# Moving splitting, normalising, weighting and bias additions from VectorE to GpSimd and ScalarE in an attention and expert kernel

## The diff under test

- The high and middle parts of q and k, cast by VectorE and ScalarE before, are cast by GpSimd, which makes the whole split (8 operations for each row). VectorE still evicts, biases and rotates q and k in one operation.
- The normalisation of the attention output (`onorm`) and the weighting of the expert's output (`ys`) go to GpSimd. ScalarE copies y out of PSUM, in two halves, each behind a task of its own (`y0`, `y1`).
- v is evicted by ScalarE as a plain copy. Its bias goes, as `bv @ Wout + bout`, into one row (`bout_bv`) which GpSimd adds to the attention output.
- In the first phase GpSimd normalises x; `xb` is gone, and the output is filled with x by one DMA from DRAM to DRAM.
- The product with v comes two steps behind the exponentials, at j == 1, with a third buffer of exponentials; before, one step behind, at j == 2.
- GpSimd no longer waits behind each of the four indirect stores of an expert; `idx_now` is gone; some DMAs are issued in another order; three loops of the first phase are unrolled.

```diff
-TASK_AT = {1: "q", 2: "k", 3: "v", 4: "c0", 5: "xe", 6: "gate0", 7: "value0", 9: "o", 10: "gate1", 11: "value1",
-           12: "c1", 14: "y"}
+TASK_AT = {1: "q", 2: "k", 3: "v", 4: "c0", 5: "xe", 6: "gate0", 7: "value0", 9: "gate1", 10: "value1", 11: "o",
+           12: "c1", 13: "y0", 14: "y1"}
...
-        probsT = sb("probsT", [P, 8, S])
+        probsT = sb("probsT", [P, 12, S])
...
@@ sync @@
-                sp.dma_start(out_rows[bass.ds(b * S, S), :].rearrange("(t p) d -> p t d", p=P), xb[:, par]
-                             ).then_inc(xb_out[par], DMA)
...
             store_parts(0)
+            sp.dma_start(out_rows, rows).then_inc(out_in, DMA)
             phase1(first_rows, 8)
...
@@ tensor @@
-                        if j == 2 and step:
-                            times_v((step - 1) // 16, (step - 1) % 16 // 4, (step - 1) % 4)
+                        if j == 1 and step >= 2:
+                            times_v((step - 2) // 16, (step - 2) % 16 // 4, (step - 2) % 4)
...
@@ scalar @@
-            def middle_part(b, n):
-                act.wait_ge(sub_done, 4 * b + n + 1)
-                nc.scalar.copy(split[:, n, 1, :], rest[:, n]).then_inc(middle_done, 1)
+            def save_v(no, b, par):
+                act.wait_ge(misc_done, no + 1)
+                after(act, pv_done, 16 * (b - 1))
+                nc.scalar.copy(v_ones[:, par, :, :, 0:HD], misc.rearrange("p (k h d) -> p k h d", k=KB, h=HEADS)
+                               ).then_inc(misc_free, 1)
...
+                elif name[0] == "y":
+                    act.wait_ge(misc_done, no + 1)
+                    after(act, ys_made, b)
+                    t = 2 * int(name[1])
+                    nc.scalar.copy(y_raw[:, t:t + 2, :].rearrange("p t d -> p (t d)"), misc[:, t * P:(t + 2) * P]
+                                   ).then_inc(misc_free, 1)
...
@@ vector @@
-                nc.vector.tensor_copy(split[:, n, 0, :], full[:, n]).then_inc(high_done, 1)
...
-            def save_v(no, b, par):
...
-            def normalise(b):
...
-            def layer_norm(b, par, u):
...
-                elif name == "y":
-                    dve.wait_ge(misc_done, no + 1)
-                    after(dve, added, DMA * 5 * b)
-                    nc.vector.tensor_tensor(
-                        ys[:], misc.rearrange("p (t d) -> p t d", t=T),
-                        w_all[:, b * T:(b + 1) * T].rearrange("p (t a) -> p t a", a=1).broadcast_to([P, T, D]),
-                        ALU.mult).then_inc(misc_free, 1)
...
@@ gpsimd @@
+            def split_qk(b, first=0, end=SPLIT_STEPS):
+                for at in range(first, end):
+                    k, n = divmod(at, 2)
+                    k += 1
+                    high, middle, low = (split[:, n, part, :] for part in range(3))
...
+                    if k == 1:
+                        after(pool, split_out, 6 * DMA * b)
+                        op = nc.gpsimd.tensor_copy(high, full[:, n])
+                    elif k == 2:
+                        op = nc.gpsimd.tensor_tensor(rest[:, n], full[:, n], high, ALU.subtract)
+                    elif k == 3:
+                        op = nc.gpsimd.tensor_copy(middle, rest[:, n])
+                    else:
+                        op = nc.gpsimd.tensor_tensor(low, rest[:, n], middle, ALU.subtract)
+                    op.then_inc(split_step, 1)
...
             gather(0)
             for b in range(B):
-                if b + 2 < B:
-                    four_subtractions(b + 2)
                 if b > 0:
-                    pool.wait_ge(misc_free, TASK_NO[b - 1, "y"] + 1)
                     add_expert(b - 1)
-                    pool.wait_ge(misc_free, TASK_NO[b, "o"] + 1)
-                    add_attention(b - 1)
                 if b + 1 < B:
                     if b > 0:
                         pool.wait_ge(misc_done, TASK_NO[b - 1, "xe"] + 1)
                     gather(b + 1)
+                if b + 2 < B:
+                    split_qk(b + 2)
+                if b > 0:
+                    normalise(b - 1)
+                    add_attention(b - 1, TASK_NO[b, "o"])
```

More of the change, by code:

```diff
@@ L59, in v_task, with qk_task @@
     return TASK_NO[(None, "v") if b == 0 else (b - 1, "v")]
+def qk_task(b, n):
+    return TASK_NO[(None, ("q", "k")[n] + "1" * b) if b < 2 else (b - 2, "qk"[n])]
 def head(g, j):
@@ L124, in attention_and_experts @@
         bqk = sb("bqk", [P, 2])
-        bv_all = sb("bv_all", [P, D])
+        bv = sb("bv", [P, 1])
+        bv_wide = sb("bv_wide", [P, P])
         bout_all = sb("bout_all", [P, D])
-        xb = sb("xb", [P, 2, T, D])
+        bout_bv = sb("bout_bv", [P, D])
         xT = sb("xT", [P, 4, S])
@@ L176, in attention_and_experts @@
         att = sb("att", [P, T, D])
+        att_sum = sb("att_sum", [P, T, D])
         w12 = sb("w12", [P, 2, 2, FF])
@@ L185, in attention_and_experts @@
         hT = sb("hT", [P, NF, S])
+        y_raw = sb("y_raw", [P, T, D])
         ys = sb("ys", [P, T, D])
@@ L249, in attention_and_experts @@
         th_made = sem("th_made")
+        ys_made = sem("ys_made")
+        att_summed = sem("att_summed")
         gathered = [sem("gathered0"), sem("gathered1")]
@@ L287, in attention_and_experts @@
         block = ctx.enter_context(nc.Block())
-        N_CONSTS, N_WEIGHTS = 4, 3
+        N_CONSTS, N_WEIGHTS = 4, 4
         @block.sync
@@ L366, in _ @@
             set_one_rows()
-            with sp.Fori(0, 2) as i:
-                phase1(first_rows, 4 * i)
+            phase1(first_rows, 0)
+            phase1(first_rows, 4)
             store_parts(0)
+            sp.dma_start(out_rows, rows).then_inc(out_in, DMA)
             phase1(first_rows, 8)
@@ L465, in _ @@
                 if b > 0:
+                    store_rden(b - 1, 1 - par)
                     spread_rden(b - 1, 1 - par)
                 if b + 2 < B:
+                    store_parts(b + 2)
                     fill_stacks(b + 2)
                 store_oT(b, par, 1)
-                store_oT(b, par, 2)
                 if b + 1 < B:
                     move_cmax(2 * b + 2, TASK_NO[b, "c1"])
+                store_oT(b, par, 2)
             store_oT(B - 1, 1, 3)
@@ L579, in first_rows @@
                     pe.wait_ge(weights_in, DMA * N_WEIGHTS)
-                    pe.wait_ge(wqk_made, 2)
+                    pe.wait_ge(wqk_made, 3)
                     for n in range(2):
-                        last = nc.tensor.matmul(misc[:, n:n + 1], bqk_row[0:1, n, :], one[0:1, 0:1], start=True,
-                                                stop=True)
-                    last.then_inc(misc_done, 1)
+                        nc.tensor.matmul(misc[:, n:n + 1], bqk_row[0:1, n, :], one[0:1, 0:1], start=True, stop=True)
+                    nc.tensor.matmul(misc[:, P:P + D], bv_wide[:], wo[:], start=True, stop=True
+                                     ).then_inc(misc_done, 1)
                     pe.wait_ge(xT_kept, 1)
@@ L593, in _ @@
             phase1(first_rows)
-            phase1(route_body, 4)
-            with pe.Fori(2, B // 4) as i:
+            for i in range(1, B // 4):
                 phase1(route_body, 4 * i)
@@ L639, in task @@
                                      ).then_inc(misc_done, 1)
-                elif name == "y":
+                elif name[0] == "y":
                     start_task(no)
-                    for t in range(T):
+                    for t in range(2 * int(name[1]), 2 * int(name[1]) + 2):
                         for f in range(NF):
@@ L683, in route_body @@
             def route_body(b, par, u):
-                if is_row(b, 5) or is_row(b, 6):
-                    middle_part(0, b - 5)
+                if is_row(b, 5):
+                    save_v(3, 0, 0)
                 act.wait_ge(xT_done, b + 1)
@@ L701, in _ @@
             phase1(route_body)
-            phase1(route_body, 4)
-            with act.Fori(2, B // 4) as i:
+            for i in range(1, B // 4):
                 phase1(route_body, 4 * i)
@@ L734, in save_oT, with save_att @@
                 nc.scalar.copy(oT[:, g % 2], psum[:, PV, :]).then_inc(oT_made, 1)
+            def save_att(no, b):
+                act.wait_ge(misc_done, no + 1)
+                after(act, att_summed, b)
+                nc.scalar.copy(att[:].rearrange("p t d -> p (t d)"), misc).then_inc(misc_free, 1)
             def task(b, s):
@@ L746, in task @@
                     nc.scalar.copy(xe[:], misc).then_inc(misc_free, 1)
+                elif name == "v":
+                    save_v(no, b + 1, (b + 1) % 2)
                 elif name == "o":
-                    act.wait_ge(misc_done, no + 1)
-                    after(act, added, DMA * 5 * (b - 1))
-                    nc.scalar.copy(att[:].rearrange("p t d -> p (t d)"), misc).then_inc(misc_free, 1)
+                    save_att(no, b - 1)
                 elif name[0] == "g":
@@ L768, in _ @@
                             task(b, s - 1)
[L769 to L772, removed]
```

(103 more changed lines are left out.)

76 lines of the change are left out of this document (22 added, 54 removed).

## The program it belongs to

```python
xn = layernorm(x)                                   # no scale, no shift
q, k, v = split_heads(xn @ Wqkv + bqkv)             # 16 heads of 8
q, k = q * emb + rotate_half(q) * emb, k * emb + rotate_half(k) * emb
att = softmax(q @ k.T / sqrt(8)) @ v                # per head, 512 x 512
att = att @ Wout + bout
probs = softmax(silu(xn @ rw1) @ rw2, over tokens)  # 16 experts
weight, token = top_k(probs, 32); weight = weight / (weight.sum() + 1e-9)
e = xn[token]
y = (silu(e @ w1) * (e @ w2)) @ w3 * weight
out = x + att + scatter_add(y at token)
```

## Where the time went without the edit

| what | before |
|---|---|
| time, median of 3 | 996.71 us |
| profiled execution: its time, its span | 996.78 us, 994.9 us |
| busy share of TensorE, VectorE, ScalarE, GpSimd | 85%, 84%, 66%, 30% |
| mean granted TensorE clock | 0.948 of full speed |
| first phase and routing, about | 0 to 150 us |
| main phase, about | 150 to 965 us, 51.6 us for each row |
| chain that ended last, by engine | VectorE 41%, TensorE 38%, ScalarE 9%, issue 5%, DMA 4% |

### Profiler output for the unedited kernel

One profiled execution on the slowest core, in us unless ns is written; L12 is line 12 of the kernel. 1 busy time (PEld: TensorE's weight loads), 2 busy tenths in 40 slices (PEclk: granted clock), 3 DMA queues, 4 the chain that ended last, 5 costly groups with the idle time before them and its releaser, 6 DMA issues.

```text
span 994.9 us, 15074 instructions
## 1 busy us (share of the span) xinstructions
PE 847.4 (85%) x5032; PEld 253.3 (25%) x5032; DVE 833.2 (84%) x1568; ACT 656.5 (66%) x1274; POOL 303.4 (30%) x268
## 2 busy tenths in 40 slices
PE   5664849999999999999999999999999999999880
PEld 2211102222323232322222222222322232323220
DVE  6977788999888888888889898989898989898510
ACT  2233006777777777777777777777777777787870
POOL 4542105022423232332333232323332333232212
PEclk9888558999999999999999999999999999999995
DMA  6698512446363626363727273636454454622212
GB/s 198 180 298 217 155 36 86 74 109 103 111 112 87 132 66 149 64 159 57 164 49 172 36 169 53 163 59 144 79 138 85 108 102 105 104 54 38 41 21 45
DMA packets 108245, 107.53 MB, mean 108 GB/s; under 512 B 18685, under 2 KB 93054, under 8 KB 105086
## 3 DMA queue, kind: packets, MB, share of 16 engines
q1 hardware_dynamic: 87946, 93.47, 37.1%
q0 software_dynamic: 19712, 12.59, 10.6%
q10 hardware_dynamic: 512, 0.53, 0.3%
HBM read 54.11 MB, written 51.90 MB: 107 GB/s over the span
## 4 chain that ended last, share of the span: by engine, by line
DVE 41%; PE 38%; ACT 9%; issue 5%; DMA 4%; SPq 2%; POOL 0%; DVEq 0%; ACTq 0%; POOLq 0%
DVE mx L853 29%; PE psum L563 11%; PE psum L538 11%; ACT probsT L765 5%; PE psum L638 4%; PE psum L644 3%; DVE gated L974 2%; PE psum L516 2%; PE psum L571 2%; DVE hT L978 2%; ACT th L753 2%; DVE probsT L815 2%; PE psum L521 2%; PE psum L551 2%; DMA logits_dram<-lg 1%
## 5 line engine op out<-in xcount | busy, mean ns | idle before, releaser
L765 ACT ACTIVATE probsT<-psum 128x512 f32<-128x512 f32 x1024 | 564.6, 605 | 199.3 <-PE psum L551 195.8
L853 DVE TENSOR_REDUCE mx<-psum 128x1 f32<-128x512 f32 x1024 | 638.8, 679 | 63.5 <-PE psum L538 61.1
L538 PE MATMUL psum<-k_stack,q_stack 48*128 48x512 bf16 x1024 | 359.5, 396 | 53.4 <-DVE mx L853 35.2
L551 PE MATMUL psum<-q_stack,k_stack 50*128 50x512 bf16 x1024 | 344.3, 386 | 1.5 <-ACT probsT L765 1.3
L563 PE MATMUL psum<-probsT,v_ones 128*32 128x512 f32 x2048 | 273.6, 606 | 2.9 <-ACT probsT L765 0.7
L538 PEld LDWEIGHTS psum<-k_stack,q_stack 48*128 48x128 bf16 x1024 | 87.2, 93 | 471.8 <-DVE mx L853 447.7
L1058 POOL DMA_INDIRECT out_dram<-ys,idx_now x64 | 100.6, 1572 | 248.3 <-DMA out_dram<-ys,idx_now 226.3
L1035 POOL TENSOR_TENSOR rest<-full,split 128x512 f32<-128x512 f32 x32 | 36.9, 1154 | 210.1 <-DVE split L838 210.1
L551 PEld LDWEIGHTS psum<-q_stack,k_stack 50*128 50x128 bf16 x1024 | 85.1, 93 | 17.8 <-ACT probsT L765 16.3
L638 PE MATMUL psum<-xe,w 128*128 128x512 f32 x128 | 72.0, 645 | 6.0 <-DVE gated L974 6.0
L1052 POOL DMA_INDIRECT xg<-xn_rows,idx_now x64 | 63.6, 994 | 19.3 <-issue 14.6
(11 more groups left out here) (87 smaller groups left out, 499.5 us busy)
## 6 DMA issues: line engine op xcount, KB each, us to landing
stack_dram<-split SPq DMA_DIRECT2D x32, 384.0 KB
q_stack<-stack_dram SPq DMA_DIRECT2D x32, 384.0 KB, 6.8
k_stack<-stack_dram SPq DMA_DIRECT2D x32, 384.0 KB, 9.7
stack_dram<-split SPq DMA_DIRECT2D x32, 256.0 KB
o_dram<-oT SPq DMA_DIRECT2D x256, 18.0 KB
probsT<-in_L_attn_x_dram SPq DMA_DIRECT2D x16, 256.0 KB, 3.6
xn_rows<-probsT SPq DMA_DIRECT2D x16, 256.0 KB, 2.9
out_dram<-xb SPq DMA_DIRECT2D x16, 256.0 KB, 3.3
```

Source lines behind the costliest of these rows:

```text
L538: nc.tensor.matmul(psum[:, SM[n % 3], :], q_stack[rows, b % SLOTS, a, m * P:(m + 1) * P], k_stack[rows, b % SLOTS, a, :], start=True, stop ...
L551: nc.tensor.matmul(psum[:, ST[m % 3], :], k_stack[rows, b % SLOTS, a, i * P:(i + 1) * P], q_stack[rows, b % SLOTS, a, :], start=True, stop ...
L765: nc.scalar.activation(probsT[:, 4 * (s % 2) + j, :], psum[:, ST[m % 3], :], ACT.Exp, scale=SCALE).then_inc(exp_done, 1)
L853: nc.vector.tensor_reduce(mx[:, chunk % 2, at:at + 1], psum[:, SM[n % 3], :], AX_X, ALU.max).then_inc(max_done, 1)
```

## Measured

The kernel now needs 4.3% less time.

The kernel takes 953.86 us (median of 4 runs, 953.51 to 954.62) against 997.32 us before in the same comparison; the ratio is 0.9565, with a 95% interval of 0.9548 to 0.9581.

A forecast was written before the change was run, and what follows sets the result against it. The prediction took the main phase, with VectorE and TensorE taking turns, to decide (about 815 of 997 us). It summed 997 - 42 (2.8 us over 15 rows) + 1 (tail) to about 955 us, range 938 to 976 us.

The forecast's parts named there:

- main term: Main phase: the whole change shortens each row by 2.8 us, 42 us over 15 rows.
- VectorE sheds 2.9 us of work a row, and most of that shortens the row: Main phase: VectorE loses two casts, normalisation, weighting and v's eviction, 2.9 us a row; 2.8 us a row taken overall.
- y in two halves is bridged better: Main phase: TensorE's 1.98 us y task, cut in two, is bridged better by three buffers of maxima; no separate size.
- ScalarE sheds two casts of about 0.51 us: Main phase: ScalarE loses two casts of about 0.51 us, one of them standing on the chain.
- ScalarE and GpSimd have room: Main phase: ScalarE has 12 us free in 50; GpSimd roughly doubles to 30 to 35 us a row and should fit.
- TensorE, with 47.6 us of work in a row, allows at most 4 us: Main phase: TensorE, busy 47.6 of 51.6 us with unchanged work, limits the gain to 4 us a row.
- The first phase counts nothing: First phase: VectorE sheds normalising, but GpSimd takes it and the copy comes in one piece; no gain or loss counted.
- way to the other side: Main phase: GpSimd slows maxima, 0.08 us on half of 1024, 41 us; first-phase stall 4 us; about 1001 us; slower 0.07.
- The tail gains one addition, 1 to 2 us: Tail: one added GpSimd addition lengthens it by 1 to 2 us.

## Review

### Why the prediction was right in time and direction, and wrong in its main term

The main cause of the 43 us is the new schedule of TensorE, not VectorE's lighter load. With the schedule alone put into the kernel before (the product with v two steps behind its exponentials and earlier in the step, y in two halves, the output projection two tasks later), and every cast, eviction and product on its old engine, the kernel took 961.66 us instead of 995.28 us, ratio 0.9665; a row of the main phase went from 51.61 to 48.96 us. The full change brings it to 48.00 us, so what is added by moving work is 0.96 us of the 3.61 us.

- *VectorE sheds 2.9 us of work a row, and most of that shortens the row (2.8 us counted for the whole change).* This step failed. Added to the new schedule, the move of work gave 0.96 us a row. With three of the moved operations, 2.2 us a row, put back on VectorE, a row was 0.27 us longer and the kernel took 954.79 us against 953.86 us; with only the casts of the high parts put back, 0.85 us a row, it was 0.66 us longer (961.67 us). Where the product with v and the y task were as before and the rest of the change was kept, a row was only 1.38 us shorter than in the kernel before (50.23 us, the kernel 985.85 us). The prediction read VectorE's idle time in front of its maxima rightly as waiting for scores that tasks delayed, and then priced VectorE's load instead of the delay.
- *What seems to speak for the prediction.* With all of these operations put back on VectorE under the new schedule the kernel took 991.89 us, almost as long as before. That is mostly a collision that neither the kernel before nor the kernel after has: in 12 of the 13 rows from 180 us on a cast ran beside a subtraction of GpSimd and took 1.95 to 1.98 us instead of 0.43 us, and these rows are 50.6 to 51.5 us long. The one row without it took 48.96 us, as with the new schedule alone.
- *The product with v.* The prediction gave it no term and no reason for that. Put back to one step behind and later in the step, it cost 1.48 us a row and the kernel took 973.71 us; put back to its later place alone, two steps behind, it cost 0.74 us (962.61 us), so the lag and the place are half each. The likely reason for the place is seen in the chain: a product of 1.0 us and a task of 1.1 us had 0.32 us of scores between them, and have 0.54 us on both sides now, so that the three buffers of scores between TensorE and VectorE carry VectorE over each. This reason is argued and not shown: no run had more buffers.
- *y in two halves is bridged better.* Right in direction: with y in one task again and the product with v as before, a row took 50.23 us against 49.48 us, 0.75 us more. The prediction had it inside its 2.8 us without a size.
- *ScalarE sheds two casts of about 0.51 us.* The 0.51 us is the part of one cast that stands in the chain; a cast took 0.62 us. What this move was worth was not tried by itself, nor was the later place of the output projection. The two groups put back on VectorE, 0.27 and 0.66 us, already make up 0.93 of the 0.96 us.
- *ScalarE and GpSimd have room.* Right: ScalarE is busy 40.5 us of 50. GpSimd is busy 23.5 us of 50, about 22.6 us of a row against 16.9 before, so it did not double and stayed under the 30 to 35 us foreseen.
- *TensorE, with 47.6 us of work in a row, allows at most 4 us.* 3.61 us came, inside the bound, but the bound was softer than it looked: TensorE is now busy 48.2 us of 50, which is 46.3 us of a row. That is 1.4 us less than before for the same matmuls (busy time is the union of their overlapping intervals).
- *The first phase counts nothing.* Missed: it lost 5.7 us. The prediction's way to the other side had named a stall of 4 us behind the copy. The one DMA that copies the 4.2 MB of x into the output took 16.4 us to land; the load of x issued behind it took 16.1 us instead of 3.2, VectorE waited 15.66 us for it, and 10.59 us of the wait stood in the chain. With this DMA behind the first phase the kernel took 941.34 us. The Trainium skill says in "DMA: Bandwidth & Descriptors", section "Queues, rings and completion order", that each DMA engine takes the descriptors of a ring in their order. The trace agrees: the load landed 2.3 us after the copy before it.
- *The tail gains one addition, 1 to 2 us.* It lost 3.2 us (25.8 to 29.0). The addition of the bias is 1.27 us, the normalisation takes 1.26 us on GpSimd and took 0.70 us on VectorE, and from the issue of the last store to the end it is 10.0 us instead of 8.4, for which no run shows a cause.
- *The way to the other side, maxima slowed by GpSimd.* It did not come: 681 ns against 679 ns. The Trainium skill states in "SBUF — State Buffer", section "Who interferes with whom", that on trn2 a reduction never contends with GpSimd, while a cast may need the port pair that both share and then waits for a whole instruction. This case agrees on both: the cast of fp32 to bf16 took 0.43 us alone and, with the casts on VectorE and GpSimd's subtraction beside it, 1.97 us, ending 0.30 us after the subtraction.

The terms add up to 956 us (given as about 955), and 953.86 us came. That closeness is luck, because the misses cancel: the main phase got 52 us shorter, not 42, and the two ends 9 us longer (5.7 + 3.2), not 1.

### What to carry to other kernels

When two engines alternate over a few buffers, look in the chain of waits for the long pieces of the engine that runs in order and at how much short work stands between them; spreading or splitting those pieces may be worth more than taking work off the partner. An engine that is 90% busy and waits a little before each item need not be the limit: put work back on it and see, and look in the trace whether the work put back runs into something new before reading the time. A large DMA that nobody needs soon belongs behind the loads that somebody waits for.

### What the runs showed of the hardware

- A VectorE cast of 128x512 fp32 to bf16 in SBUF took 426 to 428 ns in all 32 cases of the kernel before, where GpSimd waited for it, and up to 2090 ns where GpSimd was at work. A cast of 1.97 us stopped the maxima, TensorE stood for 1.53 us, and the granted clock was 0.61 of full speed in the next 4.4 us, with a product with v at 1.86 us instead of 1.0 (the two levels, 1.2 and 2.4 GHz, mixed). The same casts on GpSimd took 0.62 us, and the maxima of that kernel 681 ns against 679 ns.
- GpSimd took 1.26 to 1.28 us for a product of two fp32 tiles of 128x512 (0.68 us on VectorE), and 1.15 us for the subtractions.
- Three operations put back on VectorE cost 0.27 us a row and two casts 0.66 us, each group alone. Both together cost 2.6 to 3.5 us in the rows where a cast ran beside a subtraction of GpSimd, and 0.96 us in the row where none did. With the casts alone one cast of 32 ran beside a subtraction; why the two meet when both groups are back was not tried.
- The DMA that copies 4.2 MB from DRAM to DRAM took 16.4 us to land. The load of 256 KB issued 2.6 us behind it by the same engine took 16.1 us, where the median load took 3.2 us, and the next DMA took 9.36 us to issue. With the copy issued behind the loads the kernel was 12.5 us shorter.
